# Seven rounds in one turn of the token loop, later ranking, paced gathers and later masking

**Profile.** The page is one execution under the profiler, slowest core; times in us unless marked ns, Lnnn a source line. Parts: engine busy times, 40 slices in busy tenths (PEclk is TensorE's granted clock), DMA queues, the critical chain, the costliest instruction groups (busy, mean ns, idle before and its releaser), DMA issues. The chain is left out here.

```text
span 9435.5 us, 151803 instructions
## 1 busy us (share of the span) xinstructions
PE 6924.6 (73%) x44262; PEld 4567.3 (48%) x44262; DVE 6038.5 (64%) x14744; ACT 4935.7 (52%) x9025; POOL 2233.9 (24%) x2197
## 2 busy tenths in 40 slices
PE   5687777777778777777778777777784447667666
PEld 4444444454444444444544444444323337566565
DVE  4767777677777677677777776776757861333332
ACT  5465555555555655555555556555437860333333
POOL 1222222222222222222222222222211212222221
PEclk8688877787787887778877788787777765777775
DMA  5544445444454444455444444445516654778878
GB/s 157 134 121 125 132 125 128 132 132 115 123 131 115 119 127 128 123 134 143 122 115 122 123 124 119 126 128 126 135 23 205 195 160 138 300 304 307 311 297 317
DMA packets 1243729, 1472.45 MB, mean 156 GB/s; under 512 B 494491, under 2 KB 1057438, under 8 KB 1232566
## 3 DMA queue, kind: packets, MB, share of 16 engines
q1 hardware_dynamic: 874518, 938.57, 33.2%
q10 hardware_dynamic: 291056, 318.54, 10.1%
q0 software_dynamic: 77360, 205.60, 9.6%
HBM read 872.39 MB, written 793.38 MB: 177 GB/s over the span
## 5 line engine op out<-in xcount | busy, mean ns | idle before, releaser
L872 DVE TENSOR_REDUCE mx<-pair 128x1 f32<-128x768 f32 x1536 | 1419.1, 953 | 455.7 <-PE pair L1065 364.5
L504 ACT ACTIVATE XT<-XT,Bn,A 110x128 f32<-110x128 f32 x3520 | 1507.9, 491 | 109.5 <-issue 83.4
L552 ACT ACTIVATE pmem<-pair 128x768 f32<-128x768 f32 x1536 | 1221.2, 819 | 625.8 <-PE pair L1095 530.1
L1065 PE MATMUL pair<-kmem,qmem 96*128 96x384 bf16 x3072 | 1085.9, 451 | 530.5 <-DVE mx L872 322.6
L959 PE MATMUL bank<-WGc,XR 128*110 128x113 f32 x7040 | 1199.2, 275 | 0.0
L648 DVE BATCH_NORM_STATS2 ST<-XT 110x6 f32<-110x128 f32 x3520 | 744.8, 279 | 626.4 <-ACT XT L487 586.2
L959 PEld LDWEIGHTS bank<-WGc,XR 128*110 128x110 f32 x7040 | 1105.1, 192 | 11.4 <-issue 11.4
L958 PE MATMUL bank<-K,XR 128*110 128x128 f32 x3520 | 1029.6, 292 | 72.7 <-DMA XR<-in_x 47.6
L1673 ACT ACTIVATE OT<-bank 128x440 f32<-128x440 f32 x704 | 507.5, 767 | 1012.4 <-PE bank L1785 827.7
L1785 PE MATMUL bank<-K,FT 110*128 110x110 f32 x3520 | 592.0, 335 | 471.5 <-DMA FT<-table 318.0
L487 ACT ACTIVATE XT<-bank 110x512 f32<-110x512 f32 (+1 forms) x896 | 528.0, 589 | 752.2 <-PE bank L959 752.1
(11 more groups left out here) (278 smaller groups left out, 11050.5 us busy)
## 6 DMA issues: line engine op xcount, KB each, us to landing
table<-current SPq DMA_DIRECT2D x32, 6050.0 KB, 21.8
FT<-table SPq DMA_DIRECT2D x352, 550.0 KB
out<-OT ACTq DMA_DIRECT2D x352, 550.0 KB, 7.7
XR<-in_x SPq DMA_DIRECT2D x864, 220.0 KB, 3.7
current<-XT ACTq DMA_DIRECT2D x96, 1210.0 KB
GR<-glog SPq DMA_DIRECT2D x384, 256.0 KB, 7.0
glog<-PG SPq DMA_DIRECT2D x160, 605.0 KB
current<-XT SPq DMA_DIRECT2D x64, 1210.0 KB
```

The lines of the kernel that those rows point to most:

```text
L504: ins = a_.activation(XT[:, h, :], XT[:, h, :], ACT.Identity, bias=Bn[:, h:h + 1], scale=A1[:, h:h + 1])
L552: a_.activation(PR[n % 4][:, :, :], halves(PS[n % 2]), ACT.Exp).then_inc(S["exp_done"], 1)
L872: v.tensor_reduce(mx[:, n:n + 1], halves(PS[n % 2]), AX.XY, ALU.max).then_inc(S["max_read"], 1)
L1065: ins = t.matmul(PS[n % 2][:, a, 0:HALF], QS[0:KROWS, h, q * 128:(q + 1) * 128], KS[0:KROWS, h, a * HALF:(a + 1) * HALF], start=True, stop ...
```

**Starting point.**

- Time, median of 3 runs: 9446.5 us (9425.69 to 9479.49)
- Profiled execution: 9437.1 us, span 9435.5 us
- TensorE busy (matmul): 6924.6 us, 73%
- VectorE busy: 6038.5 us, 64%
- ScalarE busy: 4935.7 us, 52%
- GpSimd busy: 2233.9 us, 24%
- TensorE clock granted, mean: 0.758 of full

**Computes.**

```python
y = conv(x, conv_w, padding=15, rhs_dilation=5)         # one map for an image
imp = sigmoid(gelu(batchnorm(y)))
_, idx = top_k(imp[:, 0].reshape(B, -1), 768)
idx = sort(idx, axis=1)
tokens = take(x * imp, idx) + make_pos(H * H, C)[idx]
q, k, v = heads(tokens @ w_qkv.T + b_qkv)               # 8 heads of 16
o = (softmax(q @ k.T / 4) @ v) @ w_o.T + b_o
t1 = layernorm(tokens + o)
t2 = layernorm(t1 + relu(t1 @ w1.T + b1) @ w2.T + b2)
x = x + xf.at[:, idx].set(t2)                           # x here normalized over channels first
...                                                     # experts: gate, top 8 of each, MLP, scatter-add
```

**Change tried.** The loop runs 4 turns of 7 rounds in place of 28 turns of one; the rounds of a turn are written out one behind the other, and `Later` gives each of them its products of the round's number by adding a constant. In the dense stretch the matmuls that rank the chosen pixels come at row group 21 and not 18, VectorE's use of them at 22 and not 20, and the gate logits of the tokens at 25 and not 22. The six pairs of gathers of an image's tokens wait for exponentials 28, 31, ... 43 of the round. The six transfers that mask the chosen pixels' gate logits are issued behind the transfers of Q and K in the dense stretch, and no longer right behind the gathers.

```diff
--- before.py
+++ after.py
@@ -22,6 +22,7 @@
 HALF = KTOK // 2
 NH, HD = 8, 16
 SLOTS = 6
+UNROLL = 7
 KROWS = SLOTS * HD
 E = 64
 TOPE = 8
@@ -88,6 +89,16 @@
             p = self.it * per
             self.products[per] = p if isinstance(p, int) else self.eng.snap(p)
         return self.products[per]
+
+
+class Later(Round):
+
+
+    def __init__(self, first, by):
+        self.first, self.by, self.it = first, by, first.it + by
+
+    def times(self, per):
+        return self.first.times(per) + self.by * per
 
 
 class Own:
@@ -284,9 +295,11 @@
             for n in range(4):
                 it = Round(eng, n)
                 one(it, *images(n, it))
-            with eng.Fori(4, B) as i:
-                it = Round(eng, i)
-                one(it, *images(4, it))
+            with eng.Fori(0, (B - 4) // UNROLL) as i:
+                first = Round(eng, eng.snap(i * UNROLL + 4))
+                for u in range(UNROLL):
+                    it = Later(first, u)
+                    one(it, *images(4, it))
             for n in range(B, B + 3):
                 it = Round(eng, n)
                 one(it, *images(n, it))
@@ -299,14 +312,14 @@
         TAP_ORDER = [3, 0, 1, 2, 4, 5, 6]
         TAP_LIST = [(i, j) for i in TAP_ORDER for j in range(TAPS)]
         ROOT_AT, CONV_AT, IMP_AT, HALF_AT, FACTOR_AT, TURN_MAX_AT = 1, 4, 26, 28, 31, 2
-        MASK_AT, EQ_AT, CHOOSE_AT, SEL_AT, RANK_AT = 12, 14, 17, 18, 20
+        MASK_AT, EQ_AT, CHOOSE_AT, SEL_AT, RANK_AT = 12, 14, 17, 21, 22
         TAPS_IN_SLOT = 3
         ROWS_IN_MAX = 40
         SEARCH_AT = {3 + 5 * i: i for i in range(SEARCH)}
         LIST_AT = {14: (0, 2), 16: (2, 4), 19: (4, 6), 21: (6, 8), 24: (8, 10), 26: (10, NA)}
         ROWS_IN_EXP = 28
         REST = ROWS_IN_MAX + ROWS_IN_EXP
-        TURN1_AT, WO_AT, TURN2_AT, QK_AT, V_AT, TURN3_AT, H_AT, W2_AT, TURN4_AT, LG_AT = 1, 2, 4, 5, 7, 8, 10, 12, 20, 22
+        TURN1_AT, WO_AT, TURN2_AT, QK_AT, V_AT, TURN3_AT, H_AT, W2_AT, TURN4_AT, LG_AT = 1, 2, 4, 5, 7, 8, 10, 12, 20, 25
         STORE_AT = {1: 2, 8: 3, 15: 4}
 
         def store_rows(eng, held, k, b):
@@ -438,18 +451,15 @@
                         pool.wait_ge(S["carried"], at(ka, 2, 2))
                     hold(pool, outer["pool_held"])
                     for c in range(NCH):
+                        if ka is not None:
+                            pool.wait_ge(S["exp_done"], at(ka, 48, 28 + 3 * c))
+                            hold(pool, outer["pool_held"])
                         pool.indirect_dma_start(X1n[:, c, :], None, current[:, :],
                                                 bass.IndirectOffsetOnAxis(ap=curi[:, c:c + 1], axis=0)
                                                 ).then_inc(S["tokens_in"], 16)
                         pool.indirect_dma_start(TKn[:, c, :], None, io["pos"][:, :],
                                                 bass.IndirectOffsetOnAxis(ap=pixi[:, c:c + 1], axis=0)
                                                 ).then_inc(S["tokens_in"], 16)
-                    pool.wait_ge(S["g_stored"], at(kl, 80, 80))
-                    hold(pool, outer["pool_held"])
-                    for c in range(NCH):
-                        pool.indirect_dma_start(glog.rearrange("i n a e -> (i n a) e"),
-                                                bass.IndirectOffsetOnAxis(ap=rowi[:, c:c + 1], axis=0),
-                                                negt[:, :], None).then_inc(S["masked"], 16)
                     if ka is not None:
                         pool.wait_ge(S["pv_done"], at(ka, 24, 24))
                     for n, parts in enumerate((QP, KP)):
@@ -464,6 +474,12 @@
                         for g, part in enumerate(order):
                             pool.dma_start(dst[g * HD:(g + 1) * HD, :, :], scr["parts"][n, part, :, :, :]
                                            ).then_inc(S["heads_in"], 16)
+                    pool.wait_ge(S["g_stored"], at(kl, 80, 80))
+                    hold(pool, outer["pool_held"])
+                    for c in range(NCH):
+                        pool.indirect_dma_start(glog.rearrange("i n a e -> (i n a) e"),
+                                                bass.IndirectOffsetOnAxis(ap=rowi[:, c:c + 1], axis=0),
+                                                negt[:, :], None).then_inc(S["masked"], 16)
 
             rounds(pool, one)
             pool.wait_ge(S["masked"], B * NCH * 16)
```

**After the run.** Change in run time: -1.4%.

The changed kernel takes 9318.6 us (median of 10 runs, 9259.6 to 9333.5) against 9436.5 us before (10 runs): a ratio of 0.9862, 95% interval 0.9834 to 0.9890. It is 1.4% faster. The execution that was profiled took 9359.8 us, longer than any of the timed runs.

A forecast was written before the change was run, and what follows sets the result against it. No engine fills a round: TensorE and VectorE hand over to each other and both wait. 9446.5 - 108 (turn boundaries) - 96 (later ranking) = about 9240 us, 9120 to 9370 in 8 of 10 cases.

The forecast's parts named there:

- A round's length: One turn of the loop in the token part: about 194 us in the trace, with no engine filling it.
- TensorE's wait for the choices: At the ranking: 289 / 23 = 12.4 us a round, to be filled with groups 18 to 20 by ranking three groups later.
- The boundaries between turns: Between two turns of the loop: straight code starts a turn sooner; 24 boundaries x 4.5 us = about 108 us saved.
- The later ranking: Dense stretch, ranking three groups later: transpose moves from 3157.41 to about 3154, some 3 us a round, 32 x 3 = 96 us.
- The step that failed: Behind the choices in the ranking: VectorE's own idle of 3.38 us can be closed, some 3 us a round.
- Gathers and masks: Token gathers and mask transfers: gathers have several microseconds of slack, so pacing them and moving the masks should be worth nothing.
- the rival that would have cost 256 us: Paced gathers land after the last exponential; VectorE begins tokens 8 us late in 32 rounds, about 9500 us; slower overall 0.05.

**Why the prediction was right in its time and wrong in one of its two terms.**

The forecast was 9240 us, in a range from 9120 to 9370, and the changed kernel took 9318.6. The direction held. That the time lay in the range is in part luck: the sum was made of a term that was too small and a term that did not come, and the two errors offset each other. (A round's length was given as 194 us; it is 216. TensorE's wait for the choices was given as 289 / 23 = 12.4 us a round; that is 12.6. No term of the sum used either.)

**The boundaries between turns: right, and too small.** The forecast was that 24 jumps back of the loop go and give 4.5 us each, 108 us, as VectorE would no longer wait for the turn's first score. With seven rounds in a turn and nothing else changed, the kernel took 9268.4 us against 9453.4: 185 us. This is the main cause of the gain, and no other part is needed for it: with everything changed but the loop, the kernel took 9454.2 us, nothing gained. Two parts are seen in the traces. VectorE's idle time between its last statistic and its first maximum was 4.61 us a round and is zero within a turn: 24 x 4.61 = 111 us, the forecast's term. And the 48 maxima themselves go from 60.2 to 58.0 us, by VectorE's first and last: 28 x 2.2 = 62 us, which the forecast did not have. Together 173 us. The second part is a pause of VectorE itself: it stood still ahead of its fourth maximum for 65.0 us, 22 times in 5000 us, 3 us each, and the kernel with the loop alone has no such pause. (The fourth maximum began 6.2 us behind the first and now begins 3.4 behind it; from there to the last the two kernels take 53.2 and 53.6 us.) From TensorE's first score the stretch stays at 60 us, since that score now comes some 3 us before VectorE is ready.

Neither pause is ended by a semaphore that the profile shows. TensorE's, 7.0 us, stands once a turn, 23 times in 5000 us before and 3 times after. Instruction transfers go with it: each of the 27 such pauses in the trace before holds two of 16384 bytes, and with the loop alone the 3 pauses that are left hold two each too, while 24 of the 25 changes of round without a pause have none from 1 us before the last row to 6 us behind it. VectorE's pause ahead of the fourth maximum holds one of 8192 bytes in each of 25 cases. A transfer takes some 1 us, so how the 7 us come about is not shown in full. The Trainium skill says that "A taken branch whose target isn't in the current 2-page window forces a DMA fetch of the target page before execution can continue" (Runtime: NRT & Kernel Launch, Instruction fetch mechanics). The trace agrees: these transfers stand in the pauses behind the jump.

**The later ranking: wrong, worth nothing.** The forecast was 3 us a round, 96 us, by letting TensorE go on while VectorE works out the choices. The step that failed was to take VectorE's 3.38 us of idle time behind the choices as time that the round gets back. With the loop alone the dense stretch took 83.0 us; with ranking and gathers changed as well, 82.6, and the kernel 9274.2 us against 9268.4. The idle time behind the choices was not closed: up to the end of the stretch VectorE waits 6.6 us a round for copies of the rows in the changed kernel, 6.5 before. TensorE, which makes those rows, only changed what it waits for. The wait for the choices, some 285 us in 5000, turned into 203 us for input rows and 83 us for the next transpose.

The rows are late because Q and K come back from DRAM at that time: with one head of eight brought back the wait for rows vanished. That was worth about 2 us of the stretch among rounds with the same granted clock (82.9 to 81.2); over all rounds the stretch still took 82.6, as the granted clock fell below 1.00 in its second 10 us in 15 of 29 rounds, and in 4 with all heads. TensorE then waited 300 us for the transpose, which needs VectorE's normalization behind the choices. With 3.5 us of VectorE's work ahead of the choices left out as well, the stretch fell to 77.8 us and the time by another 0.8%. So, with the rows there in time, VectorE's chain sets the end of the stretch, and TensorE's longest wait there was slack; in the full change the late rows add to it. The transpose did come sooner, as forecast (67.8 us behind the first row group, before 71.0, in medians), but the last row group starts at 82.5 us, before 82.7. VectorE never waits for the later ranking itself, which is done 2.7 us or more before it is used. Its idle time in the whole stretch is 23.2 us a round, before 22.9.

**Gathers and masks: nothing each; all parts together perhaps some 50 us.** The forecast of nothing holds for the masks: with the seven rounds in a turn and the masks' new place alone the kernel took 9264.2 us, a ratio of 0.9816 like that of the loop alone, 0.9809. The paced gathers, tried only together with loop and later ranking, cost nothing either (9274.2 us, 0.9802). The tokens were not late, the rival that would have cost 256 us: VectorE idles 2.4 us in the first 10 us of the stretch, as before. But all parts together took 9318.6 us, a ratio of 0.9862 (0.9834 to 0.9890), some 0.5% over the loop alone (0.9768 to 0.9850). The intervals overlap a little, so the loss is likely and not shown. In the profiled executions it lies mostly in the exponentials: 68.2 us a round against 65.9. They take from 59 us at a granted clock of 0.90 to 71 at 0.68; 20 of 29 rounds were over 68 us in the full change and 10 with the loop alone. The full change's own runs go with the clock too: at a mean of 0.766 and 0.767 it took 9272.6 and 9259.6 us, like the loop alone (9253.6 to 9277.8 at 0.765 to 0.767), and at 0.754 it took 9333.5 and 9359.8. Why the full change met the lower clock more often stays open.

**What to carry to other kernels.**

Look for idle time that no semaphore ends at the turn of a loop, on every engine: where it stands on the engine that the others wait for, writing several rounds into a turn takes it away. Here it was 7 us on TensorE and 3 us on VectorE in a turn of 216. A long wait on the busiest engine is worth its length only if the engine that it waits for is not itself the chain; move a wait only after asking which engine's work ends the stretch, and shorten that work first. Before an engine is let run ahead, look at whether its next input has landed by then. Before two versions' stretches are compared, sort the rounds by granted clock.

**What was not expected of the hardware.**

TensorE's clock weighs as much as the schedule. Two rounds of the kernel before, the exponentials of each with the same work (430 matmuls), by windows (us, busy time and count by engine, granted clock, DMA share, GB/s):

```profile
2592.00:2652.00 60.00, 53.09 (x430) 20.10 (x430) 42.95 (x104) 46.92 (x79) 14.91 (x14) 0.90 0.34 83
3015.00:3086.00 71.00, 64.54 (x430) 22.98 (x428) 43.22 (x104) 47.25 (x79) 16.81 (x17) 0.68 0.29 71
```

The stretch takes 59.5 us where the clock is mostly at 2.4 GHz and 71.0 us where it falls to 1.2 GHz for most of it (a mean of 0.68 is 64% of the time at half). The Trainium skill has the two levels (TensorE: Matmul & The Clock Gate, What's actually happening) and says that recent activity chooses between them; the rows show both, and that rounds of the same work get either.

The second: a transfer of 220 KB landed in 3.5 us in the median and in 16 to 19 us beside the transfers of Q and K, though these stand in another queue. They come back in packets of 12288 bytes, which took 1.3 to 1.4 us each (medians of 20 us of the dense stretch, before and after); their queue filled 61 to 64% of the DMA engines' time there. The Trainium skill says that each DMA engine takes turns between queues, a whole packet at a time (DMA: Bandwidth & Descriptors, Queues, rings and completion order); landing times that lengthen across queues agree with that, and with one head of eight brought back, in packets an eighth as long, the longest landing was 10.4 us.
